# A graph layer on one core: a norm moved to TensorE products, and a new order of ScalarE's and TensorE's work

**Trace summary.** How to read it: one execution, slowest core, us unless ns; L and a number is a source line. 1 busy time by engine, 2 the same in 40 slices (tenths; PEclk the granted TensorE clock), 3 DMA queues, 4 the chain that set the end, 5 groups by cost and what they waited for, 6 DMA issues and landing times.

```text
span 2698.4 us, 49663 instructions
## 1 busy us (share of the span) xinstructions
PE 1927.9 (71%) x9351; PEld 1616.7 (60%) x9351; DVE 2405.2 (89%) x10909; ACT 1960.5 (73%) x6192; POOL 1234.0 (46%) x1489
## 2 busy tenths in 40 slices
PE   3777588877887777676666666666777777589895
PEld 2776456555555555565555555556666666477674
DVE  6999889999999999899999999998999999666664
ACT  2888578888888888766666666667777777477775
POOL 0000176666666664044434434422565562066665
PEclk9878689999999999555555555555555555598987
DMA  5222133343434343233333333332555553266663
GB/s 167 87 89 92 37 97 108 113 122 113 124 111 125 113 120 107 83 112 122 122 119 121 122 121 116 122 98 87 163 153 157 158 154 108 79 166 163 164 159 90
DMA packets 413091, 322.48 MB, mean 120 GB/s; under 512 B 270482, under 2 KB 400301, under 8 KB 412801
## 3 DMA queue, kind: packets, MB, share of 16 engines
q1 hardware_dynamic: 381365, 288.58, 35.0%
q0 software_dynamic: 31584, 32.51, 5.7%
HBM read 182.14 MB, written 161.66 MB: 127 GB/s over the span
## 4 chain that ended last, share of the span: by engine, by line
DVE 33%; ACT 28%; PE 27%; issue 9%; DMA 1%; SPq 1%; DVEq 0%; POOL 0%; ACTq 0%; POOLq 0%
PE q L1028 14%; DVE bn_all L1450 7%; PE tp L1023 7%; ACT node_a L877 5%; ACT node_u L898 4%; ACT node_h L884 3%; ACT ut L872 3%; PE tp L1115 3%; DVE sums L1609 3%; DVE node_x L1559 2%; ACT edge_h L884 2%; ACT edge_a L877 2%; DVE edge_x L1559 2%; DVE e_u L1795 2%; PE q L1162 2%
## 5 line engine op out<-in xcount | busy, mean ns | idle before, releaser
L1028 PE MATMUL q<-w,ut 97*128 97x96 f32 x2354 | 457.5, 356 | 169.5 <-ACT ut L872 130.3
L872 ACT COPY ut<-tp 97x512 f32<-97x512 f32 (+1 forms) x590 | 336.8, 598 | 292.9 <-PE tp L1023 291.6
L1028 PEld LDWEIGHTS q<-w,ut 97*128 97x128 f32 x2354 | 399.8, 257 | 224.2 <-ACT ut L872 177.9
L1023 PE MATMUL tp<-ident,node_u 128*97 128x128 f32 x784 | 188.8, 383 | 421.9 <-ACT node_u L898 299.2
L877 ACT ACTIVATE node_a<-q,rstd_all 128x96 f32<-128x96 f32 x1568 | 395.4, 347 | 94.9 <-PE q L1028 94.2
L1023 PEld LDWEIGHTS tp<-ident,node_u 128*97 128x97 f32 x784 | 140.5, 233 | 480.8 <-ACT node_u L898 341.8
L1028 PE MATMUL q<-w1n,ut 97*128 97x96 f32 x1960 | 373.3, 355 | 1.8 <-ACT ut L872 1.8
L1028 PEld LDWEIGHTS q<-w1n,ut 97*128 97x128 f32 x1960 | 352.4, 269 | 3.1 <-ACT ut L872 3.1
L671 POOL DMA_INDIRECT zs<-z_dst,ixr x196 | 255.2, 1302 | 136.5 <-DMA zs<-z_src 69.3
L884 ACT ACTIVATE node_h<-node_x,node_nb,rstd_all 128x96 f32<-128x96 f32 x784 | 303.6, 468 | 6.8 <-DVE node_nb L1509 6.8
L671 POOL DMA_INDIRECT edge_x<-in_x_dram,ixr x196 | 256.9, 1311 | 89.2 <-issue 68.2
(11 more groups left out here) (287 smaller groups left out, 4554.4 us busy)
## 6 DMA issues: line engine op xcount, KB each, us to landing
node_x<-in_x_dram SPq DMA_DIRECT2D x196, 192.0 KB
out_dram<-node_o SPq DMA_DIRECT2D x196, 192.0 KB, 2.0
sum_tab<-sums SPq DMA_DIRECT2D x98, 192.0 KB, 1.9
hs<-h_src SPq DMA_DIRECT2D x98, 192.0 KB, 3.2
xd<-src_rows SPq DMA_DIRECT2D x25, 512.0 KB, 3.5
z_src<-edge_a SPq DMA_DIRECT2D x49, 196.0 KB, 2.6
z_dst<-ad SPq DMA_DIRECT2D x49, 196.0 KB, 2.7
zs<-z_src SPq DMA_DIRECT2D x49, 196.0 KB, 2.5
```

What stands on the lines that cost most here:

```text
L872: nc.scalar.copy(ut[0:n, k, :], TPS[k][0:n, :]).then_inc(ready.sem, 1)
L1023: i = pe.transpose(TPS[k][0:n, g * P:(g + 1) * P], rows[:, g, :], ident[:, :])
L1028: i = pe.matmul(qv(k, g), ut[0:w.shape[0], k, g * P:(g + 1) * P], w[:, :], start=True, stop=True)
```

**Timings so far.**

| What | Value |
|---|---|
| Profiled execution, time | 2700.19 us |
| Its span | 2698.4 us |
| VectorE (DVE) busy | 2405.2 us, 89% |
| ScalarE (ACT) busy | 1960.5 us, 73% |
| TensorE (PE) busy | 1927.9 us, 71% |
| Chain that ended last | DVE 33%, ACT 28%, PE 27%, issue 9% |
| Mean granted TensorE clock | 0.713 |
| ScalarE copy of a transposed unit (`copy_ut`) | 598 ns |
| An edge step (first and last small multiply of its `coef`, 339.2 and 1063.9 us, 48 steps) | 15.1 us |
| A second-layer step (its `coef`, 1154.6 and 1808.5 us, 49 steps) | 13.3 us |
| A hold step (its factors, 1876.0 and 2251.7 us, 48 steps) | 7.8 us |

**Task.**

```python
def _layer(h, src, dst, norm, n_nodes, W, b, g, be):
    h = h @ W
    msg = h[src] * norm[:, None]
    h = segment_sum(msg, dst, n_nodes) + b
    h = tanh(h)
    mu = mean(h); var = mean(square(h - mu))
    h = (h - mu) * rsqrt(var + 1e-5)
    return h * g + be

h = maximum(layernorm(x), 0)
x = x + L0(h)          # two calls of _layer, with g0, be0 and g1, be1
h = maximum(layernorm(x), 0)
x = x + L1(h)          # gated messages, mean over the edges of a target
```

**Change tried.** For the node chain and the second layer of the targets the second norm is made by TensorE: the tanh's unit, with its deviation as column 96, is transposed and multiplied by a matrix `w1z` (identity less the mean, times `g1`, and `be1` as its last row), and VectorE multiplies the product by the inverse deviation and adds x in one instruction. x for that is loaded again from HBM straight into the residual's buffer. The node chain's output moves one step later. ScalarE makes the relu outputs first, then all copies, then the tanhs, and the node's second tanh at the start of the next step; TensorE transposes the node's and the edge's units first and then multiplies. Two filler products are added in each second-layer step (five stand in each edge step as before).

```diff
+            dve.scalar_tensor_tensor(out=w1z[0:D, :], in0=ident[0:D, 0:D], scalar=-1.0 / D, in1=g1b[0:D, :],
+                                     op0=ALU.add, op1=ALU.mult)
...
+            def load_residual(u):
+                if u.within(NU):
+                    if (u - R).exists:
+                        sp.wait_ge(node.s_o.sem, node.s_o.upto(u - R))
+                    sp.dma_start(node.x1[:, u.slot], node_rows(x, u)).then_inc(node.x1_in[u.slot], 16)
...
             def step(s):                      # ScalarE
+                a, b = s - S1, s - S2
                 relu_x(node, s, NU)
-                relu_x(edge, s - S1, EU)
+                node_second(s - 1)
+                relu_x(edge, a, EU)
                 count_even(s - 1)
-                chain(node, 0, s, NU)
-                chain(edge, 2, s - S1, EU)
-                chain2(s - S2)
+                node_out(s)
+                node_copies(s)
+                edge_out(a)
+                out2(b)
+                edge_copies(a)
+                copies2(b)
+                node_first(s)
+                target_copies(a)
+                edge_tanhs(a)
+                tanh2(b)
...
+            def node_products(t):             # TensorE
+                c, a2 = node, t - 4
+                if t.within(NU):
+                    pe.wait_ge(c.s_ut1.sem, c.s_ut1.upto(t))
+                if a2.within(NU):
+                    pe.wait_ge(c.s_a2_std.sem, c.s_a2_std.upto(a2))
+                    if not t.within(NU) and (a2 - 1).exists:
+                        pe.wait_ge(c.s_ut3.sem, c.s_ut3.upto(a2 - 1))
+                    turn(c.a2[:, a2.slot], 0, DA, c.s_tp3)
+                if t.within(NU):
                     if (t - 3).exists:
                         pe.wait_ge(c.s_a2.sem, c.s_a2.upto(t - 3))
-                    product(k + 1, w1n, c.s_q2)
+                    product(0, w0, c.s_q1)
+                if a2.within(NU):
+                    pe.wait_ge(c.s_ut3.sem, c.s_ut3.upto(a2))
+                    if (a2 - 1).exists:
+                        pe.wait_ge(c.s_x1.sem, c.s_x1.upto(a2 - 1))
+                    product(1, w1z, c.s_q3, of=4)
...
             def step(s):                      # TensorE
+                a, t = s - S1, s - S2
                 if (s - S1).within(EU):
-                    busy(s)
-                chain(node, 0, s, NU)
+                    busy(s, 5)
+                elif (s - S2).within(EU):
+                    busy(s, 2)
+                node_turns(s)
+                edge_turns(a)
...
+                turn2(t)
+                node_products(s)
+                edge_products(a)
...
+                scaled2(t)
+                node_second(s)
                 fetch(s)
...
+                target_products(a)
+                first2(t)
...
             def rstds(s):                     # VectorE
-                w, u = s.c % 2, s - 4
-                beside = u.within(NU)
+                w, u, k = s.c % 2, s - 5, s - S3 - 1
+                rows, held = u.within(NU), k.within(EU)
                 series(s, 0)
...
-                for g in range(G):
-                    series(s, 1 + g)
-                    if beside:
-                        scaled(node, u, 1, G, w, g)
-                series(s, 5)
-                if (s - 2).within(NU):
-                    add_be1(node, s - 2)
+                series(s, 1)
+                if held:
+                    hold_link(k, G - 1)
+                for g in range(G):
+                    series(s, 2 + g)
+                    if rows:
...
+                        i = product_row(node, u, 1, 1, g)
+                        if g == G - 1:
+                            i.then_inc(node.s_x1.sem, 1)
+                    if held and g < G - 1:
+                        hold_link(k, G - 2 - g)
                 series(s, 6)
...
+            def product_row(c, u, q, b, g):
+
+                o = G if c is node else 0
+                return dve.scalar_tensor_tensor(out=c.x1[:, u.slot, g, :], in0=qv(q, g),
+                                                scalar=c.rstd[b][:, u.c % 2, o + g:o + g + 1], in1=c.x1[:, u.slot, g, :],
+                                                op0=ALU.mult, op1=ALU.add)
```

More of the change, by code:

```diff
@@ L283, in __init__ @@
                 self.nb = sb(name + "_nb", [P, 2, G])
[L284 removed]
+                self.z = sb(name + "_z", [P, G, D]) if name == "edge" else None
                 self.loaded = (ring_sems(name + "_loaded") if name != "e2"
@@ L300, in __init__ @@
                     self.s_relu = sem(name + "_relu")
-                self.s_xb = sem(name + "_xb") if name != "e2" else s_falls.again(1)
+                self.s_xb = None if name == "node" else sem(name + "_xb") if name != "e2" else s_falls.again(1)
+                if name == "node":
+                    self.x1_in = ring_sems("node_x1_in")
+                    self.s_a2_std, self.s_tp3, self.s_ut3, self.s_q3 = (
+                        sem(f"node_{k}") for k in ("a2_std", "tp3", "ut3", "q3"))
+                if name == "e2":
+                    self.s_a2_std, self.s_tp3, self.s_ut3, self.s_q3 = (
+                        k.again(EU) for k in (edge.s_a1_std, edge.s_tp2, edge.s_ut2, edge.s_q2))
                 if name != "edge":
@@ L337, in build @@
         hd3, sums3 = xd, sums
-        eg3, ab3, ex3, ln3 = node.z, node.h[:, 0], edge.z, node.h[:, 1]
+        eg3, ab3, ex3, ln3 = edge.u[:, 0, :, 0:D], node.h[:, 0], edge.z, node.h[:, 1]
         firsts, masked, masked2 = (msg[:, :, :].rearrange("p g d -> p (g d)")[:, k * P:(k + 1) * P]
@@ L419, in build @@
         in3_loaded = hd_stored.again((0, EU + 1, 16))
-        sum3_stored = sum_stored.again((0, EU, 16))
+        sum3_stored = rows_in.again((0, EU, 16))
         s_ix3, s_ixput3 = s_ix1.again(EU), s_now.again(2 * SEARCH)
         s_tp3, s_ut3, s_q3 = (c.again(EU) for c in (edge.s_tp1, edge.s_ut1, edge.s_q1))
-        s_tanh3, s_abs3, s_ea3, s_ln3 = (c.again(EU) for c in (edge.s_a1, edge.s_ut2, edge.s_a2, edge.s_h))
+        s_tanh3, s_ea3, s_ln3 = (c.again(EU) for c in (edge.s_a1, edge.s_a2, edge.s_h))
+        s_abs3 = e2.s_ut3.again(EU + 1)
         s_m3, s_gt3 = s_msg.again(EU), edge.s_x1.again(EU)
@@ L550, in load2, with load_residual2 @@
                     sp.dma_start(zd2[:, u.slot, 0:n, :], edge_rows(z_dst, u)).then_inc(zd2_loaded[u.slot], 16)
+            def load_residual2(u):
+                if u.within(EU + 1):
+                    n = 1 if u.j is None and u.c == EU else G
                     if (u - R).exists:
-                        sp.wait_ge(e2.s_xb.sem, e2.s_xb.upto(u - R))
-                    sp.dma_start(e2.x[:, u.slot, 0:n, :], edge_rows(x_dst, u)).then_inc(e2.loaded[u.slot], 16)
+                        sp.wait_ge(e2.s_o.sem, e2.s_o.upto(u - R))
+                    sp.dma_start(e2.x1[:, u.slot, 0:n, :], edge_rows(x_dst, u)).then_inc(e2.loaded[u.slot], 16)
             def load_overlay(u):
@@ L868, in _, with copy_ut @@
         def _(act):
-            def copy_ut(k, n, before, ready, u):
+            def copy_ut(k, n, before, ready, u, to=None):
                 act.wait_ge(before.sem, before.upto(u))
-                nc.scalar.copy(ut[0:n, k, :], TPS[k][0:n, :]).then_inc(ready.sem, 1)
+                nc.scalar.copy(ut[0:n, k if to is None else to, :], TPS[k][0:n, :]).then_inc(ready.sem, 1)
             def tanh(to, k, scale, before, ready, u, n=G):
@@ L908, in relu_x @@
                     i.then_inc(s_ud.sem, 1)
[L910 to L924, removed]
-                        act.wait_ge(zs_stored[(t - R).slot], zs_stored.upto(t - R))
[L926 to L933, removed]
@@ new lines, in node_out, with node_copies @@
+            def node_out(t):
+                u, c = t - 6, node
+                if u.within(NU):
+                    if (u - 2).exists:
+                        act.wait_ge(c.s_o.sem, c.s_o.upto(u - 2))
+                    relu_x1(c, 0, G, u, t)
+            def node_copies(t):
+                if t.within(NU):
+                    copy_ut(0, DA, node.s_tp1, node.s_ut1, t)
+                if (t - 2).within(NU):
+                    copy_ut(1, DA, node.s_tp2, node.s_ut2, t - 2)
+                if (t - 4).within(NU):
+                    copy_ut(0, DA, node.s_tp3, node.s_ut3, t - 4, 4)
@@ new lines, in node_first, with node_second, edge_out @@
+            def node_first(t):
+                if t.within(NU):
+                    tanh(node.a1[:, t.slot, :, 0:D], 0, node.rstd[0][:, t.c % 2, 0:G], node.s_q1, node.s_a1, t)
+            def node_second(t):
+                u = t - 2
+                if u.within(NU):
+                    tanh(node.a2[:, u.slot], 0, node.rstd[1][:, t.c % 2, 0:G], node.s_q2, node.s_a2, u)
+            def edge_out(t):
+                u, c = t - 5, edge
+                if u.within(EU):
+                    if (u - R).exists:
+                        act.wait_ge(hs_stored[(u - R).slot], hs_stored.upto(u - R))
+                    relu_x1(c, 0, G, u, t)
```

(164 more changed lines are left out.)

125 lines of the change are left out of this document (63 added, 62 removed).

**Forecast.** VectorE was taken to set the pace in edge, second-layer and hold steps. Gains of 25 (edges), 80 (second layer), 25 (hold) and some 10 us (before the edges) sum to 140 us, so 2560 us; range 2450 to 2690 us.

**After the run.** Run time went up by 3.7%.

The changed kernel takes 2799.39 us (median of four runs, 2791.17 to 2811.79) against 2700.79 us for the kernel before (four runs as well, 2697.43 to 2702.77): the ratio is 1.0372, with a 95% interval of 1.0350 to 1.0394. It is slower by 99 us.

A forecast was written before the change was run, and what follows sets the result against it.

The forecast's parts named there:

- VectorE's saving: Work taken off VectorE: about 1.2 us a node step, about 2.5 us in all a second-layer step.
- VectorE sets the pace in the hold steps: Hold steps (7.8 us): VectorE, busy 97%, sets the pace; room for 0.5 us a step, 25 us.
- The second layer would give 80 us, if the clock rose: Second-layer steps (13.3 us): 1.6 us gained a step, 80 us, expecting that TensorE's clock mostly rises.
- The edge steps would give 25 us: Edge steps (15.0 us): VectorE, busy 98%, sets the pace; 0.5 us gained a step, 25 us in 49 steps.
- The steps before the edges would give some 10 us: Steps before the edges: a gain of some 10 us, the smallest term.
- The way to the other side: Clock stays at 0.50, lengthening second-layer and hold steps: about 2870 us, half of that 2720 us; chance of slower 0.19.

**Why the prediction was wrong.**

Forecast were 2560 us and a range of 2450 to 2690 us; measured were 2799 us. The forecast was a sum of four terms, 140 us of gain in all. Beside them is what each stretch did against the kernel before, in the changed kernel and in the one in which the two orders named below were put right (us, from the starts of VectorE's `var_all`):

| Steps | Forecast | Changed kernel | Two orders put right |
|---|---|---|---|
| 1 to 28, before the edges | -10 | +52.0 | +18.2 |
| 28 to 77, edges | -25 | -18.4 | -18.6 |
| 84 to 134, second layer | -80 | +7.9 | +6.9 |
| 141 to 190, hold | -25 | +38.3 | -13.6 |

**The main cause.** With the work taken off VectorE, the steps came to be set by loops in which TensorE and ScalarE wait for each other, and in the steps before the edges and in the hold steps these loops are longer than the step of the kernel before. Before the edges ScalarE's relu output (1.6 us) now stands, behind the search's counts, ahead of the copies that TensorE waits for; in the hold steps the same, and besides, VectorE's series waits for the products of the step before. With only these orders put right, the copies first before the edges, and the copies first and the product rows behind the series in the hold steps, the kernel took 2701.6 us in place of 2799.4 us, 1.0018 times the kernel before (0.9995 to 1.0041). So these orders, priced at nothing in the forecast, account for the 99 us of loss. The 80 us of gain that the second layer was to bring are missing for another reason, given below, and stay open in part.

**VectorE's saving: right.** About 1.2 us a node step and 2.5 us a second-layer step were forecast. VectorE's busy time a step fell by 1.2 us in the edge steps, 2.3 us in the second layer and 1.4 us in the hold steps (busy share times step length, before less after).

**VectorE sets the pace in the hold steps, because it is busy 97% of them: wrong.** The forecast took the busy share for the pace. The chain of waits in the hold steps of the kernel before runs past VectorE (window 1920 to 2220 us, shares by engine and line):

```profile
by line: PE q L1028 45.4%; PE tp L1023 25.9%; ACT node_u L898 13.7%; ACT node_a L877 12.2%; issue 2.6%; ACTq L875 0.2%; ACTq L168 0.2%
```

Tanh, relu input, transposes and products already took turns through the whole step of 7.8 us, at a clock of 0.50, beside a VectorE that was just as long. While that loop stood, taking 1.4 us from VectorE could give nothing; a third set of transposes and products, and the relu output, made it longer, 8.5 us a step at a clock of 0.65. With the copies first and the product rows behind the series, the same work took 7.3 us a step at a clock of 0.79 in one kernel and 7.5 us at 0.74 in another: then most of the forecast 0.5 us a step came. The Trainium skill (Perfetto Trace Analysis, section Identifying the Most-Contended Engine) says that the most contended engine is the one with the highest occupancy, with other measures for TensorE and the DMA, and to optimize it first; in the hold steps of this kernel VectorE at 97% was that engine, and less work on it did not shorten the step until the two orders were changed.

**The second layer would give 80 us, if the clock rose: the clock rose, the gain did not come.** This was the largest term. VectorE did set the pace there before; beside time called issue the chain holds almost nothing else (window 1200 to 1800 us):

```profile
by line: DVE bn_all L1450 20.4%; issue 15.6%; DVE sums L1609 8.0%; DVE e_u L1795 6.9%; DVE edge_x L1559 6.7%; DVE node_x L1559 6.0%; DVE power L1477 3.9%; DVE node_z L1543 3.5%; DVE e_z L1543 3.5%; DVE node_x L1532 3.4%; DVE e_o L1598 3.4%;
```

The clock went from 0.50 to 0.85, as forecast, and the step stayed at 13.6 us. The term was made from sums of busy time, with no wait in it; the chain after shows time on TensorE and ScalarE in turn (window 1300 to 1800 us), VectorE nowhere among the larger shares:

```profile
by line: PE q L1097 29.4%; PE tp L1092 15.2%; PE tp L1251 10.8%; ACT ut L894 10.2%; ACT e_h L906 9.0%; issue 8.3%; ACT node_h L906 5.8%; ACT node_u L920 4.5%; ACT node_a L899 3.8%; ACT edge_a L899 2.6%; ACTq L904 0.3%; ACTq L893 0.3%; ACTq 
```

TensorE's lines make 55% of it, and ScalarE's copies, relus and tanhs some 36%, in turns. Without the two filler products the clock fell to 0.66 and the step grew to 14.6 us, so the fillers are not what ate the gain. No run made this step shorter: with the product rows behind the series it stayed at 13.6 us, and with the copies ahead of the relu output it took 15.8 us. Which link would have to go is not known.

**The edge steps would give 25 us: the number was near, its reason is not shown.** They gave 18 us, at a clock of 1.00, with ScalarE at 93%. The reason given was a VectorE at 98% that sets the pace. The chain of the edge steps before runs past VectorE here too (window 500 to 900 us); over all its lines ScalarE has 63%, TensorE 25% and VectorE nothing:

```profile
by line: PE q L1028 15.8%; issue 11.1%; ACT node_a L877 9.7%; ACT ut L872 9.4%; ACT node_h L884 9.1%; ACT edge_h L884 7.3%; ACT edge_a L877 6.5%; PE tp L1115 6.2%; ACT node_u L898 6.1%; ACT edge_u L898 6.0%; ACT ud L906 5.3%; ACT ad L877 3.
```

VectorE's saving and the new orders on ScalarE and TensorE all fall into these steps, and what each gave was not measured apart. In part the forecast was lucky here.

**The steps before the edges would give some 10 us: wrong by 62 us.** They lost 52 us. ScalarE's new order had been priced at nothing; only its new copy was in the sum. With the copies put ahead of the relu output a step fell from 12.3 to 10.7 us, and the stretch lost 18 us in place of 52 us; in the kernel before, the relu output put ahead of the copies, with the norms left on VectorE, made a step 10.9 us in place of 9.95 us. The order costs 0.7 to 1.7 us a step, since kernels that were alike up to the edges differed by 0.7 us there; the rest, 0.7 us a step at least, comes with the other parts of the change, and how it divides between the added products and TensorE's and ScalarE's further orders was not measured apart.

**The way to the other side was seen, but by another mechanism.** It had the clock staying at 0.50. The clock rose in the second layer (0.85) and in the hold steps (0.65), and the kernel was slower all the same.

**What to carry to other kernels.**

Before work is taken off an engine that is 97% busy, look in that very stretch at the chain of waits: a loop between two other engines can be as long, and then the relief buys nothing while that loop stands, and any work that moves into the loop is paid in full. The chain names one of several paths that may be equally long, so it tells where relief alone can fail, not where a change of several parts must. Where two loops of one length hold a step, undoing either alone shows nothing, so cut both before a cause is dropped. An order of work that fits a step with two chains can be wrong in a step with one; choose it by stage, and measure it, since the relu output first also made the two-chain step of the kernel before longer, 17.2 us in place of 15.3 us.

**What the runs showed of the hardware.**

- VectorE's new row, which reads a product from PSUM, takes 311 ns; the row that it replaces, reading SBUF, took 313 ns. No penalty shows.
- TensorE's granted clock differed by stretch and by kernel with the waits in it. In the hold steps it was 0.50 before, 0.65 after, and 0.79 with both loops cut; in the edge steps it went from 1.00 to 0.76 when a wait of 2.2 us for ScalarE's copies came into each step. The same eight matrix instructions (`w1z`) took 1.92 us in one hold step of the changed kernel and 1.06 us in the next, so a value between 0.50 and 1.00 is a mean over both levels, 1.2 and 2.4 GHz. The Trainium skill (TensorE: Matmul & The Clock Gate, section What's actually happening) says that the default state is throttled and that activity releases the throttle; the runs agree: with the filler products taken out of the second layer the clock fell from 0.85 to 0.66.
- Two filler products a second-layer step saved 57 us net in 50 steps, at a clock of 0.85 with them against 0.66 without.
